# Attention and scan steps rearranged: where scores, softplus and query blocks are made

### What does this kernel compute?

```python
def layer(x, ctx):                       # x [32, 32, 512], ctx [32, 257, 384], float32
    # 1. cross attention, 16 heads of 32
    xn, cn = layernorm(layernorm(x)) * ln_g + ln_b, layernorm(ctx) * tln_g + tln_b
    q, k, v = xn @ q_w + q_b, cn @ k_w + k_b, cn @ v_w + v_b
    x = x + softmax(q k^T / sqrt(32)) v
    # 2. selective scan over the 32 rows of a batch, 16 states
    u = layernorm(x)
    delta = softplus(u @ Wd + bd)
    Bm, Cm = u @ Wb + bb, u @ Wc + bc
    h = exp(delta * A) * h + (delta * u) * Bm   # A = -exp(A_log)
    x = x + sum_n(h * Cm) + u * D_skip
    # 3. mixture of 8 experts (top 2, width 1408) and a shared expert (704)
    return x + moe(layernorm(x))
```

### What was edited?

PE's scores are issued in two pairs right behind the keys, with the last batch's transposes between the pairs and the values behind. ScalarE runs its exponentials in the same pairs, with the probability copies between, and the decay exponentials behind them. On VectorE the read product moves to the head of the next step, the drive product behind the maxima, and the scan to the end of the step, behind the probability scaling. The softplus is begun at r=2 and ended at r=3, where `du` is made by VectorE. The block-diagonal queries are written by four transfers a step into a buffer zeroed once; the 257th value row is loaded from DRAM as one row per step, so that its probabilities need no isolation; B and C of the scan are spread by two transfers from SyncE's queue in place of one from GpSimd's. ScalarE's tables are loaded by hand, one set for exponential and logarithm. GpSimd keeps the small powers and column copies.

```diff
+            def spread(at, loaded):
+
+                sp.dma_start(BC[:, at:at + NS, :].rearrange("p n t -> p (n t)"),
+                             bc_dram[at:at + NS, :].rearrange("n t -> (n t)").unsqueeze(0).to_broadcast([P, NS * P])
+                             ).then_inc(loaded, 16)
+
+            def load_diag(b, p):
+
+                at_least(sp, s_done, (b - 1) * DB)
+                for j in range(HG):
+                    rows = slice(j * DH, (j + 1) * DH)
+                    sp.dma_start(q_diag[rows, p, :, j, :], qT[rows, :, bass.ds(b * L, L)]).then_inc(qd_loaded[p], 16)
+
+            def load_last_row(b, p):
+
+                at_least(sp, y_done, b - 1)
+                sp.dma_start(last_row[0:1, p, :], lv_dram[bass.ds(b, 1), :]).then_inc(last_row_loaded[p], 16)
+
+            sp.wait_ge(lv_ready, 1)
+            sp.dma_start(lv_dram[:, :], last_v[0:B, :]).then_inc(lv_stored, 16)
+            sp.wait_ge(diag_zero, 1)
+            sp.wait_ge(q_evac, 2 * DB)
+            load_diag(0, 0)
+            sp.wait_ge(lv_stored, 16)
...
+                if attend and not is_int(b, B - 1):
+                    load_diag(b + 1, 1 - r % 2)
+                if attend:
+                    load_last_row(b, r % 2)
...
-                    at_least(sp, BC_loaded, (g - 1) * 16)
+                    at_least(sp, drive_ready, (g - 1) * DB)
                     sp.wait_ge(bcT_ready, g)
                     sp.dma_start(bc_dram[:, :], bcT[:, :]).then_inc(bc_stored, 16)
+                    sp.wait_ge(bc_stored, g * 16)
+                    spread(0, B_loaded)
+                if r == 3 and one:
+                    at_least(sp, read_ready, (g - 1) * DB)
+                    spread(NS, C_loaded)
...
-            pool.memset(own_row[:, :, :], 0.0).then_inc(own_zero, 1)
+            pool.memset(q_diag[:, :, :, :, :], 0.0).then_inc(diag_zero, 1)
...
-            def query_diag(b, p):
-
-                at_least(pool, s_done, (b - 1) * DB)
...
-            def last_row(b, p):
-
-                at_least(pool, pT_done[NT], b - 1)
-                pool.wait_ge(prob_ready, (b + 1) * DB)
-                pool.tensor_tensor(last_prob[:, p, :, :], prob[:, p, :, NM:N].to_broadcast([P, DB, B]),
-                                   own_row[:, bass.ds(b, 1), :].to_broadcast([P, DB, B]), ALU.mult).then_inc(lp_ready, 1)
...
-                        query_diag(b + 1, 1 - r % 2)
...
-                    pool.dma_start(BC[:, :, :].rearrange("p n t -> p (n t)"),
-                                   bc_dram.rearrange("n t -> (n t)").unsqueeze(0).to_broadcast([P, 2 * NS * P])).then_inc(BC_loaded, 16)
-
-                    at_least(pool, drive_ready, (g - 1) * DB)
-                    pool.wait_ge(dt_ready, g)
-                    pool.tensor_tensor(du, dt, qT[:, :, bass.ds((g - 1) * P, P)], ALU.mult).then_inc(du_ready, 1)
...
+            def read_block(h, m):
+                dve.wait_ge(state_ready, h * DB + m + 1)
+                dve.wait_ge(C_loaded, (h + 1) * 16)
+                dve.tensor_tensor(drive, state, BC[:, NS:, :], ALU.mult).then_inc(read_ready, 1)
+
+            def maxima(b, p, blocks):
+                for m in blocks:
+                    dve.wait_ge(s_done, b * DB + m + 1)
+                    dve.tensor_reduce(neg_max[:, p, m:m + 1], SC[m % 2][:, 0:N], AX_X, ALU.max,
+                                      negate=True).then_inc(max_ready, 1)
+
...
+            def first_sum(h):
+
+                dve.wait_ge(yt_done, h + 1)
+                dve.tensor_tensor(tile_of(x_sb, h), tile_of(x_sb, h), R0[:, :], ALU.add).then_inc(x1_ready, 1)
+                dve.wait_ge(const_ready, 2)
+                dve.wait_ge(x1_ready, h + 1)
+                tile_stats(0, h)
+
...
+            def pre_softplus(h):
+                dve.wait_ge(delta_done, h + 1)
+                dve.tensor_tensor(dt_pre, R0[:, :].rearrange("p (c t) -> p c t", c=DB),
+                                  col["bd"].unsqueeze(2).to_broadcast([P, DB, P]), ALU.add).then_inc(pre_ready, 1)
+
+            def one_plus(h):
+                dve.wait_ge(pexp_done, h + 1)
+                dve.tensor_scalar_add(dt_one, dt_exp, 1.0).then_inc(one_ready, 1)
+                dve.wait_ge(one_ready, h + 1)
+                dve.scalar_tensor_tensor(dt_exp, dt_one, 1.0, dt_exp, ALU.subtract, ALU.subtract).then_inc(dt_chain, 1)
+
+            def softplus(h):
+                dve.wait_ge(dt_chain, h * 3 + 1)
+                dve.wait_ge(inv_exp, h + 1)
+                dve.tensor_tensor(dt_exp, dt_exp, dt_one, ALU.mult).then_inc(dt_chain, 1)
+                dve.scalar_tensor_tensor(dt, dt_pre, 0.0, dt, ALU.max, ALU.add).then_inc(dt_chain, 1)
+                dve.wait_ge(dt_chain, h * 3 + 3)
+                dve.tensor_tensor(dt, dt, dt_exp, ALU.subtract).then_inc(dt_ready, 1)
+                dve.wait_ge(dt_ready, h + 1)
+                dve.tensor_tensor(du, dt, qT[:, :, bass.ds(h * P, P)], ALU.mult).then_inc(du_ready, 1)
...
                 ahead = attend and not (isinstance(b, int) and b >= B - 2)
+                before = last_block(g, r, one, two)
+                now = ssm_block(g, r, one, two)
                 if ahead:
                     context_stats(b + 2, g * 2 + (r // 2 + 1), p)
...
                 if before:
                     h, m = before
                     n = h * DB + m + 1
...
+                    read_block(h, m)
+                if before:
                     if m == 0:
                         at_least(dve, ssm_done, h)
...
+                    for i in range(SUM_STEPS):
+                        if i == 0:
+                            dve.wait_ge(read_ready, n)
+                            if ahead:
+                                dve.wait_ge(cs_done, (b + 3) * NT)
+                        else:
+                            dve.wait_ge(sum_ready, (n - 1) * SUM_STEPS + i)
                         state_add(n, i)
+                        if i == 0 and ahead:
+                            context_moments(b + 2, p)
+                        if i == 1 and ahead:
+                            context_var(b + 2, p)
                     dve.wait_ge(sum_ready, n * SUM_STEPS)
                     dve.scalar_tensor_tensor(yT[:, m, :], qT[:, m, bass.ds(h * P, P)], col["D_skip"][:, m:m + 1], y_sum,
                                              ALU.mult, ALU.add).then_inc(ssm_ready, 1)
...
+                elif ahead:
+                    dve.wait_ge(cs_done, (b + 3) * NT)
+                    context_moments(b + 2, p)
+                    context_var(b + 2, p)
+                if attend:
+                    maxima(b, p, (0, 1))
+                if r == 3 and one:
+                    softplus(g - 1)
+                if attend:
+                    maxima(b, p, (2, 3))
+                if now and r != 3:
+                    drive_block(*now)
+                if r == 1 and one:
+                    first_sum(g - 1)
+                if r == 3 and two:
+                    second_sum(g - 2)
+                if attend:
+                    softmax_scale(b, p)
+                if r == 1 and one:
+                    first_norm(g - 1)
+                if r == 3 and two:
+                    second_norm(g - 2)
+                if now and r == 3:
                     drive_block(*now)
                 if ahead:
                     context_normalise(b + 2, p)
...
+                if r == 2 and one:
+                    pre_softplus(g - 1)
                 if now:
                     scan_block(*now)
                 if r == 2 and one:
...
+                    one_plus(g - 1)
...
+        EXP_LN_SET = 6
+        SILU_SET = 18
+
         @block.scalar
         def _(act):
+            def table(no):
+                act.add_instruction(mybir.InstLoadActFuncSet(name=nc.get_next_instruction_name(),
+                                                             engine=mybir.EngineType.Activation, act_func_set_id=no))
+
+            table(EXP_LN_SET)
...
-                act.copy(last_probT[0:B, p, :], Y0[0:B, :]).then_inc(pT_evac[NT], 1)
+                act.copy(last_probT[0:1, p, :], Y0[0:1, :]).then_inc(pT_evac[NT], 1)
...
+            def exponentials(b, p, blocks):
+                for m in blocks:
+                    act.wait_ge(max_ready, b * DB + m + 1)
+                    act.activation(prob[:, p, m, :], SC[m % 2][:, 0:N], ACT.Exp, bias=neg_max[:, p, m:m + 1],
+                                   accum_out=prob_sum[:, p, m:m + 1]).then_inc(exp_done, 1)
+
+            def first_softplus(h):
+                act.wait_ge(pre_ready, h + 1)
+                act.activation(dt_exp, dt_pre, ACT.Abs).then_inc(abs_done, 1)
+                act.wait_ge(abs_done, h + 1)
+                act.activation(dt_exp, dt_exp, ACT.Exp, scale=-1.0).then_inc(pexp_done, 1)
+
+            def second_softplus(h):
+                at_least(act, du_ready, h)
+                act.wait_ge(one_ready, h + 1)
+                act.activation(dt, dt_one, ACT.Ln).then_inc(ln_done, 1)
```

(137 more changed lines are left out.)

61 lines of the change are left out of this document (8 added, 53 removed).

### What did one profiled run look like?

How to read it: one execution, slowest core, us unless ns; L and a number is a source line. 1 busy time by engine, 2 the same in 40 slices (tenths; PEclk the granted TensorE clock), 3 DMA queues, 4 the chain that set the end, 5 groups by cost and what they waited for, 6 DMA issues and landing times.

```text
span 1513.6 us, 19765 instructions
## 1 busy us (share of the span) xinstructions
PE 1267.8 (84%) x6502; PEld 963.1 (64%) x6503; DVE 958.1 (63%) x1395; ACT 741.0 (49%) x1741; POOL 205.1 (14%) x227
## 2 busy tenths in 40 slices
PE   2899988789787897878966568979999999999990
PEld 1466666566565666566644223429989998899980
DVE  7233358888787787888779893124546645476664
ACT  1244567566665666656754541013444544455550
POOL 5011112212222121221210003000000000000004
PEclk9999999999898998989986788999999999999995
DMA  5000020200202002020013103222546646367655
GB/s 206 21 21 22 22 77 11 78 22 12 77 10 77 21 11 76 10 77 11 1 56 116 56 0 118 97 84 84 161 147 206 185 145 186 122 205 230 187 158 184
DMA packets 134121, 135.90 MB, mean 90 GB/s; under 512 B 6530, under 2 KB 108212, under 8 KB 132916
## 3 DMA queue, kind: packets, MB, share of 16 engines
q1 hardware_dynamic: 129300, 106.21, 22.6%
q0 software_dynamic: 4768, 29.00, 5.2%
HBM read 122.47 MB, written 12.71 MB: 89 GB/s over the span
## 4 chain that ended last, share of the span: by engine, by line
PE 62%; DVE 19%; issue 8%; ACT 5%; POOL 4%; DMA 1%; DVEq 0%; POOLq 0%; ACTq 0%; SPq 0%
PE T L1474 10%; PE K L1474 9%; PE K L1296 7%; PE S L1482 7%; DVE work L825 7%; PE K L1304 6%; PE S L1314 3%; DVE work L778 2%; DVE work L867 2%; PE T L1360 2%; PE Y L1482 2%; PE K L1250 2%; PE K L1360 2%; DVE work L818 2%; PE R L1395 2%
## 5 line engine op out<-in xcount | busy, mean ns | idle before, releaser
L1296 PE MATMUL K<-work 128*128 128x257 f32 x768 | 191.0, 406 | 49.8 <-ACT work L1075 49.7
L978 DVE TENSOR_TENSOR w_part<-ffn,w_part 128x1536 fp32r<-128x1536 f32 x91 | 159.6, 1755 | 91.2 <-ACT w_part L1202 90.7
L1296 PEld LDWEIGHTS K<-work 128*128 128x128 f32 x768 | 151.4, 204 | 78.8 <-ACT work L1075 56.4
L1304 PE MATMUL K<-work 128*128 128x512 f32 x384 | 170.1, 592 | 0.0
L1474 PE MATMUL T<-xgT,w_part 128*128 128x256 f32 (+1 forms) x1056 | 157.4, 299 | 10.2 <-issue 6.8
L1474 PEld LDWEIGHTS T<-xgT,w_part 128*128 128x128 f32 x1056 | 150.0, 191 | 20.7 <-issue 12.4
L1112 ACT ACTIVATE work<-work 128x124 f32<-128x124 f32 x512 | 151.1, 385 | 12.3 <-DVE work L825 10.1
L1474 PE MATMUL K<-xgT,w_part 128*128 128x256 f32 (+1 forms) x1056 | 155.3, 296 | 0.0
L836 DVE TENSOR_REDUCE work<-S 128x1 f32<-128x257 f32 x128 | 53.6, 423 | 150.0 <-PE S L1314 149.0
L1202 ACT CAST w_part<-ffn 128x1536 fp32r<-128x1536 f32 x91 | 133.9, 1476 | 27.0 <-PE Y L1482 26.8
L1474 PEld LDWEIGHTS K<-xgT,w_part 128*128 128x128 f32 x1056 | 146.1, 190 | 0.0
(11 more groups left out here) (207 smaller groups left out, 1933.2 us busy)
## 6 DMA issues: line engine op xcount, KB each, us to landing
ffn<-in_L_ffn_Wg SPq DMA_DIRECT2D x91, 256.0 KB, 2.9
ffn<-in_L_ffn_Wu SPq DMA_DIRECT2D x91, 256.0 KB, 3.2
ffn<-in_L_ffn_Wd SPq DMA_DIRECT2D x91, 256.0 KB, 3.7
work<-bc_scratch POOLq DMA_DIRECT2D x8, 2048.0 KB, 7.5
work<-in_ctx SPq DMA_DIRECT2D x32, 384.0 KB, 3.1
ffn<-slot_rows SPq DMA_DIRECT2D x9, 768.0 KB, 4.9
slot_outs<-y_out SPq DMA_DIRECT2D x8, 512.0 KB, 3.5
x_sb<-in_x SPq DMA_DIRECT2D x2, 1024.0 KB, 7.8
```

The costliest lines, as they stand in the source:

```text
L978: dve.tensor_tensor(w_part[:, c % WS, 1, :, :], w_raw[:, c % WS, :, :], w_part[:, c % WS, 0, :, :], ALU.subtract).then_inc(w_low, 1)
L1296: ins = mm(KV[m % 2][:, 0:N], k_w_sb[:, c, m * P:(m + 1) * P], ctxT[:, p, c, 0:N], start=(c == 0), stop=(c == CB - 1))
L1304: ins = mm(KV[n % 2][:, :], ctxT[:, p, c, n * P:(n + 1) * P], v_w_sb[:, c, :], start=(c == 0), stop=(c == CB - 1))
```

### What were the times without the change?

| | |
|---|---|
| median of 3 runs | 1517.63 us (1516.54 to 1518.15) |
| the profiled execution | 1515.36 us, span 1513.6 us |
| busy, whole span | TensorE 84%, VectorE 63%, ScalarE 49%, GpSimd 14% |
| busy, 100 to 200 us | TensorE 94.8 us, VectorE 35.0 us |
| busy, 500.54 to 596.08 us | TensorE 79.1 us, VectorE 76.7 us, ScalarE 60.9 us, GpSimd 20.3 us |
| scans start (r=3, 0, 2, 3) | 500.54, 523.35, 567.28, 596.08 us |
| VectorE, one instruction | scan 4.4 us, drive 2.28 us, read 2.29 us, maximum 0.43 us, context statistics 0.55 us (2), context normalise 0.43 us (2), probability scaling 0.29 us (4), sum into x 0.68 us, its statistics 0.69 us, softplus step 0.69 us (3), one-plus 0.42 and 0.69 us |
| VectorE, four halving sums | 2.73 us |
| ScalarE, one instruction | softmax exponential 0.47 us and its sum 0.19 us (4), probability copy 0.52 us (3), Ln or Exp of the softplus 0.63 us |

### Faster or slower?

Faster: a run takes 3.7% less time than it did.

The kernel after takes 1459.43 us (1458.21 to 1463.13, 4 runs) against 1517.09 us before (four executions; the first three gave the 1517.63 above): 57.7 us less, a ratio of 0.9625 with a 95% interval of 0.9605 to 0.9645. The prediction was 1488 us, with a range of 1468 to 1513. The time fell almost twice as far as forecast and lies outside the range.

The account below looks back on a forecast made before the run. The prediction took a chain across engines as the bound: 4 x 20.8 + 8.1, or 91.3 us a group, 4.2 less; six groups give 25 us, the rest perhaps 5, hence 1488 us, range 1468 to 1513.

Parts of the forecast that it names:

- the kernel is bound by a chain, and which one: Four-step group: VectorE and TensorE each busy some 80% of 95.5 us; new loop runs scan, VectorE, ScalarE, scan, 20.8 us.
- The 67 us of waiting for scores: VectorE's waits for scores, put at 67 us in the stretch where the change acts.
- the size of the loop's terms: New loop from scan to decay exponentials: durations from the table summed to 20.8 us, with 0.2 of handover.
- The r=1 step: Step r=1 adds about 1.0 us to the loop, for sum and statistics ahead of the scaling.
- the r=3 step: Step r=3 adds about 6 us: softplus between the maxima, then its second sum and drive product.
- the one-plus: Work at the end of step r=2, said to add 1.1 us.
- the start and the attention-only steps: Start, first softplus group and tail may give 5 us more; early attention-only steps, TensorE busy 95%, gain little.
- TensorE's work as nearly unchanged: Across the change: little of the removed work is TensorE's.
- GpSimd beside VectorE: VectorE's skip term takes 0.90 us beside GpSimd's product, 0.35 without; about 0.6 us back per step.
- Table loads: ScalarE loads two tables of 1.28 us in mid-softplus, where VectorE waits 20 us; the change takes them out.
- The strongest way to the other side: Decay and softplus waits plus late query transfers or TensorE: 2.5 us in each of 24 steps, 1547 us; slower 0.08.

### Why the time fell, and why the prediction was wrong

**The main cause is the new order of the steps on TensorE, ScalarE and VectorE: 47.8 us.** This is the difference between two kernels that have all the rest of the change and differ in the order alone: 1487.1 us with the old order, 1439.3 with the new. (In both, the value row and the probabilities of the 257th key stand in tiles of 128 rows, 127 of them zero, so that the product has its old shape.) In the old order VectorE waited 11.3 us in a group of four steps for scores: 5.3 for the first pair, which came behind the values (5.3 us of TensorE's work), and 5.9 for the second pair, which itself waited for ScalarE's exponentials. With the scores right behind the keys, in two pairs with the transposes between, only 3.5 us for the second pair are left. A group fell from 92.2 to 85.65 us, the start by 5.1 us and each attention-only step by 1.1.

The rest of the account: table loads gone, 22.1 us (the kernel before with only those changed took 1494.9 us against 1517.0); the other moves, most of them off GpSimd, by difference, 7.4 us (29.5 less 22.1), of which the product for the block-diagonal queries was measured by itself at 4.5 in the new order; and a cost of 20.1 us for the product over a single row, since the changed kernel took 1459.4 us and the same with tiles of 128 rows 1439.3. That is -47.8 - 22.1 - 7.4 + 20.1 = -57.2 us, against -57.7 measured. The terms add up because they are steps of one way from the old kernel to the new; by another way they would be sized otherwise. With the single-row product in both kernels the order was worth 68 us (1527.4 against 1459.4).

**Right: the kernel is bound by a chain, and which one.** The prediction said that the new loop runs from the scan through sums and first maximum on VectorE, then through ScalarE's four exponentials, three copies and sixteen decay exponentials back to the scan. The trace after shows it: the scan waits 1.45 us for the last decay exponential in the r=0 step and 0.7 us in r=2. In r=1, where VectorE also makes a sum, its statistics and a normalise, the scan waits for nothing. The 67 us of waiting for scores that the prediction named are those of 300 to 860 us; in one group they were 12.0.

**The step that failed: the size of the loop's terms.** The loop was summed to 20.8 us and measured 19.4. The exponentials and the copies between were counted as 4.3 us by their single durations and took 3.25 (577.54 to 580.79), since the reading of the row sum runs under the next exponential and the copies follow 0.47 us apart; VectorE's part and the handover were 0.3 us too long. The r=1 step was put at 21.8 and took 20.2, r=2 at 20.8 and took 19.3. So 4.2 us a group were forecast and 8.5 came: the six groups from the first scan on fell by 47.1 us (567.2 to 520.1) where 25 were forecast. That is 22 of the some 27 us that the forecast was short.

**Nearly right by accident: the r=3 step.** By the prediction's terms (20.8, 1.1 for the one-plus and 6 for softplus, second sum and drive product) it is 27.9 us, and it took 28.1. But the loop in it is 1.4 us shorter than that, and 1.4 of the 28.1 is the single-row product that the prediction had not seen: with tiles of 128 rows it takes 26.7.

**Too little: the start and the attention-only steps.** Five us were allowed for the start, the first softplus group and the tail; outside the six groups the profiled span fell by 9.6. The first batch's probabilities came 7.6 us earlier (79.4 against 87.0 us). Its scores no longer stand behind its values, which is 5.1 of it by the two kernels that differ in the order alone, and two idle stretches before it are gone: the table load ahead of ScalarE's first work, and GpSimd's masks ahead of the first inverse deviation. The attention-only steps, of which the prediction said that they gain little, got 0.4 us slower (17.9 to 18.3); the order gave 1.1 and the single-row product took 1.5.

**Not foreseen: the single-row product.** The prediction took TensorE's work as nearly unchanged. The change makes the product for the 257th key run over one row instead of 128, and a batch's outputs rose from 2.7 to 4.1 us. It cost 20.1 us, 8.5 of them before the first scan.

**Right in kind, small in the end: GpSimd beside VectorE.** The prediction counted 0.6 us a step for VectorE's skip term, freed of GpSimd's product beside it. The term did fall, from 0.91 to 0.37 us. But putting GpSimd's query product back into the changed kernel cost 4.5 us and not the 14 that 0.6 us in each of 24 steps would make; it met the skip term in 9 of 32 steps only. The Trainium skill, "GPSIMD Engine Reference", in the section "Key points", says that GpSimd shares its SBUF interfaces with VectorE and that it contends with VectorE instructions that have two SBUF inputs. The trace with the product put back agrees for the skip term, at 1.26 against 0.35 us.

**Table loads.** The prediction named them at 1.28 us each; two left each softplus and one the start. The Trainium skill, "ScalarE: Activation LUTs", in the section "Table sets: the hidden batching unit", says that one set holds both exponential and logarithm. The runs agree: with that set loaded by hand the softplus needs no load, and VectorE's wait in mid-softplus fell from 3.4 to 0.8 us when nothing else was changed.

**The strongest way to the other side did not come.** It was that late query transfers or a late TensorE add to the wait for decay. In a whole group of the changed kernel, 566 to 653 us, no engine waited for a transfer. TensorE was late where it ran full (length of the stretch, then PE's busy time, and the clock third from the end):

```profile
605.73:625.07 19.34, 19.34 (x116) 15.74 (x116) 16.93 (x27) 13.16 (x41) 1.01 (x2) 1.00 0.05 14
```

In this r=2 step it was busy for all 19.34 us, and the next step's first maximum waited 1.0 us for it.

What stays open: of the new order only the spread of the softplus over two steps was taken out by itself. That lost 45 us, partly through TensorE's clock, but it shows that the new order needs the spread and not that the spread gains: the step with the softplus in it takes 26.7 us in the new order and 25.9 in the old, with tiles of 128 rows in both, while the other three fell by 1.7 to 3.0 us each. How the 47.8 us divide among the score pairs, the scan's place and the read product was not measured; that they come from the shorter waits for scores is read from the traces.

### What carries over to other kernels?

Where several engines pass one tile around, ask what stands between a producer's last input and its product: 5.3 us of values that nobody waited for stood ahead of the scores here, and the new order, which moves them behind, was worth more (47.8 us) than all the work taken away or moved (29.5 us). When summing a chain from a profile, take the distance between the starts of consecutive instructions, not their single durations. And look at a shape that becomes smaller: a product over one row instead of 128 cost more, not less.

### What did the runs show of the hardware?

- **A product over one row among products over 128 rows is slow.** Four blocks of outputs took 4.1 us with it and 2.7 us when the row was padded with zeros to 128, and the kernel took 20.1 us more. The 128-row products next to it grew as well (four in 0.71 instead of 0.61 us). The Trainium skill, "TensorEngine Tiling (Array Packing)", in the section "Key Properties", says that a change of tiling mode drains the engine. That would fit, but no run here shows which mode the single row took.
- **TensorE's clock turns a wait into a longer one.** In the changed kernel with the softplus back in one step, TensorE stood still for 4.6 us; then the granted clock was 0.50, and scores and values took 2.05 and 7.13 us in place of 1.03 and 5.31. The kernel before had it too: after 7.8 us of waiting for key copies twelve key products took 5.3 us at a clock of 0.54, where twelve at full clock had taken 2.77 just before. In the changed kernel's r=3 step the clock is 0.97 instead of 0.82. The Trainium skill, "TensorE: Matmul & The Clock Gate", in the section "What's actually happening", gives the same two levels, 1.2 GHz after idling and 2.4 GHz when busy.

The two rows of the kernel before:

```profile
570.07 2.77 PE L1296 MATMUL K<-work 128*128 128x257 f32 x12
580.65 5.30 PE L1296 MATMUL K<-work 128*128 128x257 f32 x12 [7.82 <-ACT work L1075]
```
